# A decoder layer on one core: long-row loads, norms on ScalarE, the last tile's FFN in halves, and a new order

## The edit

- **Loads.** Tensors that are needed together are laid out side by side on the host and loaded by one DMA with one long row per partition: Wq, bq/bv, a small table and xT of batch 0 (`first`); the latent keys; W_qr with W_kr; Wo with bo repeated on 128 rows; the context with the rope tables. The order of the loads is new.
- **T1, T2.** The 192 rows of w_kc_q were two halves of 96 partitions; they are now 128 rows of all heads and 64 rows of two halves of the heads stacked on 128 partitions. T1 follows.
- **Norms.** `norm_1` and `norm_2` (the product with 1/root) move from VectorE to ScalarE. For the third norm the mean comes from an added column of tern3 (its row sums) in the O3 matmul, and the sum of squares from a Square activation on ScalarE; GpSimd scales it. `bn_stats` and `bn_aggr` go.
- **Last tile.** Z, tanh, both gates, gain, maximum, rounding, HT and its copy run as two halves of 512 columns for tile 15.
- **Q** has three buffers, before two. The arctanh series on GpSimd is 8 terms at once instead of a chain of 18 steps.
- **Order.** The lists of all engines and several PSUM banks are new; the first list has 13 warm-up matmuls before T2, before 27, and the end has 40, before 36.

```diff
-            sp.dma_start(wqT1[:], a["wqT1"]).then_inc(ld_q, 16)
-            sp.dma_start(bqv[:], a["bqv"]).then_inc(ld_q, 16)
-            sp.dma_start(xT[:, 0], a["xT"][:, 0]).then_inc(ld_xT[0], 16)
-            sp.dma_start(lat_k_raw, a["latT"]).then_inc(ld_lat, 16)
-            sp.dma_start(lat_v_raw, a["lat"]).then_inc(ld_lat, 16)
-            sp.dma_start(ctx_sb[:], a["ctxT"]).then_inc(ld_ctx, 16)
-            sp.dma_start(rope_sb[:], a["rope"]).then_inc(ld_ctx, 16)
-            sp.dma_start(wqrT, a["wqrT"]).then_inc(ld_T1, 16)
-            sp.dma_start(wkrT, a["wkrT"]).then_inc(ld_T1, 16)
-            for u in range(2):
-                sp.dma_start(wkcqT[u], a["wkcqT"][u]).then_inc(ld_T2, 16)
-            sp.dma_start(woT1[:], a["woT1"]).then_inc(ld_wo, 16)
-            sp.dma_start(bo_row[:], a["bo"].to_broadcast([P, D])).then_inc(ld_wo, 16)
+            sp.dma_start(first[:, 0:KD * D + 2 * KD + 2 * TERMS + KD * SEQ], a["first"]).then_inc(ld_q, 16)
+            sp.dma_start(lat_raw, a["lat"]).then_inc(ld_lat, 16)
+            sp.dma_start(region_r[:], a["wqkr"]).then_inc(ld_T1, 16)
+            sp.dma_start(xT[:, 1], a["xT"][:, 1]).then_inc(ld_xT[1], 16)
+            sp.dma_start(region_c[:, 0:(H + PAIRS) * HK], a["wkcqT"]).then_inc(ld_T2, 16)
+            sp.dma_start(wo_bo[:], a["wo_bo"]).then_inc(ld_wo, 16)
             sp.dma_start(wv1, a["wv1"]).then_inc(ld_wv, 16)
-            sp.dma_start(xT[:, 1], a["xT"][:, 1]).then_inc(ld_xT[1], 16)
+            sp.dma_start(xT[:, 2], a["xT"][:, 2]).then_inc(ld_xT[2], 16)
+            sp.dma_start(ctx_rope[:], a["ctx_rope"]).then_inc(ld_ctx, 16)
...
             def T1_(u, *freed):
...
-                        mm = pe.matmul(ps_T1[u][0:QH, h * DC:(h + 1) * DC],
-                                       wqrT[rows, c, u * QH:(u + 1) * QH], wkrT[rows, c, :],
-                                       start=True, stop=True)
+                        dst = (ps_T1[0][:, h * DC:(h + 1) * DC] if u == 0 else
+                               ps_T1[1][rows, e * 512 + c * DC:e * 512 + (c + 1) * DC])
+                        mm = pe.matmul(dst, wqrT[rows, c, 0:P] if u == 0 else wqrT[rows, c, P:DCQ],
+                                       wkrT[rows, c, :], start=True, stop=True)
             def T2_(*freed):
...
-                           T1[u][:, h * DC:(h + 1) * DC], wkcqT[u][:, h, :],
+                           T1[1][rows, c * DC:(c + 1) * DC] if u else T1[0][:, h * DC:(h + 1) * DC],
+                           wkcqT[1][rows, c, :] if u else wkcqT[0][:, h, :],
...
-            warm(9, wide[0]); Q(0); warm(4, wide[0], p_warm, 1); L1(0)
-            warm(5, wide[0], p_warm, 2); L1(1, a_L1, 1); warm(5, wide[0], p_warm, 3)
-            T1_(0, a_L1, 2); T1_(1, p_warm, 4); warm(4, wide[1], a_T1, 1); T2_()
-            PT1(0, a_T1, 2); Q(1, a_Q, 1); WB(); T2T(a_T2k, 1); L1(2, p_warm, 5); WF(a_Q, 2)
+            warm(9, wide[0]); Q(0); warm(4, wide[0], p_warm, 1); L1(0); T1_(0)
+            T1_(1, p_warm, 2); L1(1, a_L1, 1); Q(1, a_Q, 1); T2_(a_T1, 2); WB(a_Q, 2)
+            L1(2, a_L1, 2); PT1(0, a_T2k, 1); T2T(a_T1, 1); WF(); A_(0, a_PT1, 1)
...
+            def norm_1(n):                       # ScalarE; before a VectorE tensor_scalar
+                act.wait_ge(g_rt1, n + 1)
+                since(act, p_X1T, n - 5)
+                since(act, v_y2, n - 5)
+                act.activation(x1[n % 6], y1_row[:, 0:D], ACT.Copy, scale=root1[:]).then_inc(a_ln1, 1)
+            def norm_2(n):                       # ScalarE; before a VectorE tensor_scalar
+                act.wait_ge(g_rt2, n + 1)
+                since(act, v_y3, n - 3)
+                since(act, g_xg, n - 3)
+                since(act, a_sqx, n - 3)
+                act.activation(x2[n % 4], y2_row[:, 0:D], ACT.Copy, scale=root2[:]).then_inc(a_ln2, 1)
+            def square_3(n):                     # ScalarE
+                act.wait_ge(v_lm3, n + 1)
+                act.wait_ge(v_y3, n + 1)
+                act.activation(junk_3, y3_row, ACT.Square, bias=less_mean3[:], accum_out=var3[:]
+                               ).then_inc(a_sq3, 1)
             def root_3(n):                       # GpSimd
-                pool.wait_ge(v_bn3, n + 1)
+                pool.wait_ge(a_sq3, n + 1)
+                pool.tensor_scalar(spread3[:], var3[:], 1.0 / D, LN_EPS, ALU.mult, ALU.add
+                                   ).then_inc(g_sp3, 1)
+                pool.wait_ge(g_sp3, n + 1)
                 pool.tensor_tensor(root3[:], spread3[:], minus_half[:], ALU.pow).then_inc(g_rt3, 1)
             def residual_3(n):                   # VectorE
...
+                dve.tensor_scalar(less_mean3[:], ps_O3[:, D:D + 1], dq3[:, n % 2:n % 2 + 1], -1.0 / D,
+                                  ALU.mult, ALU.mult).then_inc(v_lm3, 1)
                 dve.scalar_tensor_tensor(y3_row, ps_O3[:, 0:D], dq3[:, n % 2:n % 2 + 1], x2[n % 4],
                                          ALU.mult, ALU.add).then_inc(v_y3, 1)
-            def moments_3(n):
-                dve.wait_ge(v_y3, n + 1)
-                dve.bn_stats(stats[:], y3_row).then_inc(v_st3, 1)
-                dve.wait_ge(v_st3, n + 1)
-                dve.bn_aggr(moments[:], stats[:]).then_inc(v_mom3, 1)
-                dve.wait_ge(v_mom3, n + 1)
-                dve.tensor_scalar(spread3[:], moments[:, 1:2], LN_EPS, None, ALU.add
-                                  ).then_inc(v_bn3, 1)
...
+            def sums_3():                        # VectorE, once
+                dve.wait_ge(c_tern, 3)
+                link(dve.tensor_reduce(sums3[:], tern3[:, :, 0:D], AX, ALU.add))
+                dve.tensor_copy(tern3[:, :, D], sums3[:]).then_inc(c_tern, 1)
...
-            largest_h(14); norm_3(12); scale_h(14); gate_1(15); gate_2(15); residual_3(13)
+            scale_h(14); gate_1(15, 0); gate_2(15, 0); norm_3(12); gate_1(15, 1); gate_2(15, 1)
+            residual_3(13); largest_h(15, 0); largest_h(15, 1); scale_h(15); norm_3(13)
```

More of the change, by code:

```diff
@@ L26 @@
 TOPK = 4
+QRING = 3
+TERMS = 8
 DC, RR, DCQ, HK = 64, 64, 192, 128
-QH = DCQ // 2
 FF = 1024
@@ L98, in decoder_layer @@
         x3 = [region_q[:, 3200 + k * D:3200 + (k + 1) * D] for k in range(2)]
+        junk_3 = region_q[:, 3712:3712 + D // 2].bitcast(BF16)
         region_c = sb("region_c", [P, 2 * H * HK])
-        wkcqT = [region_c[0:QH, u * H * HK:(u + 1) * H * HK].rearrange("p (h k) -> p h k", h=H)
-                 for u in range(2)]
+        wkcqT = [region_c[:, 0:H * HK].rearrange("p (h k) -> p h k", h=H),
+                 region_c[:, H * HK:(H + PAIRS) * HK].rearrange("p (c k) -> p c k", c=PAIRS)]
         woTx = region_c[:, :].rearrange("p (h d) -> p h d", h=H)
@@ L115, in decoder_layer @@
         region_t = sb("region_t", [P, 2 * WIDE])
-        T1 = [region_t[0:QH, u * WIDE:(u + 1) * WIDE] for u in range(2)]
-        w_raw = [region_r[:, :], region_t[:, :], w3_raw[:].rearrange("p c d -> p (c d)")]
-        QT = [sb(f"QT_{k}", [P, KD, SEQ]) for k in range(2)]
+        T1 = [region_t[:, 0:WIDE], region_t[:, WIDE:WIDE + PAIRS * DC]]
+        w_raw = [region_r[:, :], region_t[:, :], w3_raw[:]]
+        QT = [sb(f"QT_{k}", [P, KD, SEQ]) for k in range(QRING)]
         Ls = [sb(f"Ls_{k}", [P, WIDE]) for k in range(2)]
@@ L167, in decoder_layer @@
         ch = sb("ch", [P, 3])
+        peaks = sb("peaks", [P, 2])
         dq3 = sb("dq3", [P, 2])
[L169 to L170 removed]
+        sums3 = sb("sums3", [P, FC])
+        less_mean3 = sb("less_mean3", [P, 1])
+        var3 = sb("var3", [P, 1])
         spread3 = sb("spread3", [P, 1])
@@ L189, in decoder_layer @@
         ps_O3 = small[1]
-        ps_T2 = wide[2]
+        ps_T2 = wide[0]
         ps_T2T = wide[2]
-        ps_WF = small[1]
-        ps_WB = small[0]
-        ps_S3 = small[1]
+        ps_WF = small[0]
+        ps_WB = small[1]
+        ps_S3 = small[0]
         ps_Z = (wide[2], wide[1])
-        ps_B = (wide[1], wide[2], wide[0], wide[2])
+        ps_B = (wide[1], wide[2], wide[1], wide[0])
         ps_V = (wide[2], wide[2])
-        ps_T1 = (wide[1], wide[0])
+        ps_T1 = (wide[2], wide[0])
         ps_A = (wide[0], wide[2])
-        ps_C = (wide[2], wide[2])
+        ps_C = (wide[0], wide[2])
+        ps_Z_last = (wide[1], wide[0])
+        ps_HT_last = (wide[1], small[0])
         def low_halves(ap):
@@ L208, in decoder_layer @@
         hT16 = ps_HT[:, 0:FF // 2].bitcast(F16)
+        hT16_last = [bank[:, 0:FF // 2].bitcast(F16) for bank in ps_HT_last]
         xqT16 = ps_XQT[:, 0:D].bitcast(F16)
@@ L244, in since, with columns, inner, nth @@
                 eng.wait_ge(sem, count)
+        def columns(half):
+            return slice(0, FF) if half is None else slice(half * FF // 2, (half + 1) * FF // 2)
+        def inner(w, half):
+            return ps_Z[w] if half is None else ps_Z_last[w]
+        def nth(n, half):
+            return n + 1 if half is None else n + 1 + half
         def heads(ap):
@@ L327, in T2_ @@
                 bank_of(*freed)
```

(60 more changed lines are left out.)

600 lines of the change are left out of this document (304 added, 296 removed).

## The program it belongs to

```python
# attention 1: 16 heads of 16, latent keys L = 64
Q = x @ Wq.T + bq;  V = x @ Wv.T + bv
topk, idx = top_k(Q . latent / 4, 4);  w = softmax(topk)
x = layernorm(x + (w @ latent[idx] + V) @ Wo.T + bo)
# cross-attention: 16 heads, K = 128, DC = 64, DCQ = 192, R = 64
q_big = (x @ Wq.T) @ w_kc_q;  q_r = q_big @ W_qr;  k_r = rope(ctx) @ W_kr
attn = softmax(q_r . k_r)
x = layernorm(x + ((attn @ rope(ctx)) @ w_kc_kv) @ Wo.T)
# FFN, 256 -> 1024 -> 256; bit(x, w, g) = quant8(g * rmsnorm(x)) @ ternary(w).T
# ternary(w) = round(tanh(w / mean|w|)) * arctanh(mean|w|)
h = silu(bit(x, w1, g1)) * bit(x, w2, g2)
x = layernorm(x + bit(h, w3, g3))
```

## The kernel as it stood

| | |
|---|---|
| time, median of 3 | 367.8 us (362.32 to 368.04) |
| profiled execution, its own time | 366.7 us |
| span of its trace | 364.8 us |
| PE busy | 335.7 us (92%), 2549 matmul records |
| DVE busy | 311.2 us (85%), 776 |
| ACT busy | 261.4 us (72%), 467 |
| POOL busy | 247.4 us (68%), 223 |
| DMA | 17.58 MB in 6597 packets, 3680 of them under 2 KB |

### Its profile

How to read it: one execution, slowest core, us unless ns; L and a number is a source line. 1 busy time by engine, 2 the same in 40 slices (tenths; PEclk the granted TensorE clock), 3 DMA queues, 4 the chain that set the end, 5 groups by cost and what they waited for, 6 DMA issues and landing times.

```text
span 364.8 us, 7459 instructions
## 1 busy us (share of the span) xinstructions
PE 335.7 (92%) x2549; PEld 249.6 (68%) x2549; DVE 311.2 (85%) x776; ACT 261.4 (72%) x467; POOL 247.4 (68%) x223
## 2 busy tenths in 40 slices
PE   8889998997799879999899989899999999998684
PEld 4587785785677557777677767677877778666342
DVE  2763467699979999989989999999999898998984
ACT  2536898972758549867889778578998588688762
POOL 3263725679976588794984959478879746768551
PEclk9969999999989999999999999999999999999999
DMA  7999920000000000000000000000000000000001
GB/s 214 237 364 362 368 109 2 0 3 1 2 0 2 1 3 0 2 0 17 6 11 16 1 1 2 16 15 3 2 14 3 14 16 0 16 16 14 5 27 44
DMA packets 6597, 17.58 MB, mean 48 GB/s; under 512 B 864, under 2 KB 3680, under 8 KB 5728
## 3 DMA queue, kind: packets, MB, share of 16 engines
q1 hardware_dynamic: 6560, 17.11, 13.9%
HBM read 15.01 MB, written 2.10 MB: 47 GB/s over the span
## 4 chain that ended last, share of the span: by engine, by line
PE 43%; DVE 19%; POOL 18%; issue 12%; DMA 4%; ACT 2%; SPq 1%; POOLq 0%; DVEq 0%; ACTq 0%
PE wide L501 6%; PE small L539 6%; DMA region_c<-in_wkcqT 4%; PE wide L560 3%; PE wide L485 3%; PE wide L516 3%; POOL region_c L1344 3%; PE wide L434 3%; PE wide L422 2%; DVE m L997 2%; PE small L457 2%; POOL P L1320 2%; PE wide L334 2%; POOL Ls L1300 2%; PE wide L527 2%
## 5 line engine op out<-in xcount | busy, mean ns | idle before, releaser
L539 PE MATMUL small<-V_sb,PT_sb 128*128 128x256 f32 x256 | 58.7, 382 | 1.5 <-DVE y_row L1028 1.5
L539 PEld LDWEIGHTS small<-V_sb,PT_sb 128*128 128x128 f32 x256 | 47.6, 190 | 9.7 <-DVE y_row L1028 2.3
L1285 POOL TENSOR_TENSOR Ls<-Ls,m 128x1024 f32<-128x1024 f32 x16 | 31.4, 1961 | 28.2 <-DVE mask L1011 28.2
L501 PE MATMUL wide<-B_sb,x1T 128*128 128x512 f32 x192 | 49.6, 407 | 0.0
L1344 POOL TENSOR_TENSOR region_c<-region_c,region_q 128x1024 f32<-128x1024 f32 x16 | 33.2, 2072 | 16.4 <-DVE region_c L1135 13.6
L501 PEld LDWEIGHTS wide<-B_sb,x1T 128*128 128x128 f32 x192 | 35.5, 188 | 9.8 <-issue 1.4
L1292 POOL TENSOR_TENSOR mask<-mask,r 128x1024 f32<-128x1024 f32 x16 | 31.5, 1967 | 15.4 <-DVE r L1020 15.4
L1300 POOL TENSOR_TENSOR Ls<-Ls,mask 128x1024 f32<-128x1024 f32 x16 | 38.0, 2372 | 2.7 <-ACT Ls L753 2.0
L997 DVE MAX8 m<-Ls 128x8 f32<-128x64 f32 x256 | 33.9, 208 | 4.8 <-ACT Ls L740 4.7
L1320 POOL TENSOR_TENSOR P<-P,r 128x1024 f32<-128x1024 f32 x16 | 32.1, 2007 | 8.6 <-DVE r L1075 8.6
L560 PE MATMUL wide<-tern,region_k 128*128 128x512 bf16 x128 | 31.8, 379 | 0.9 <-ACT region_k L837 0.7
(11 more groups left out here) (177 smaller groups left out, 882.2 us busy)
## 6 DMA issues: line engine op xcount, KB each, us to landing
xT<-in_xT SPq DMA_DIRECT2D x8, 256.0 KB, 8.8
region_q<-in_wqx SPq DMA_DIRECT2D x1, 2048.0 KB, 17.7
region_c<-in_woTx SPq DMA_DIRECT2D x1, 2048.0 KB, 7.3
out_x<-region_q SPq DMA_DIRECT2D x16, 128.0 KB, 1.7
region_c<-in_wkcqT SPq DMA_DIRECT2D x2, 768.0 KB, 12.6
region_r<-in_w1T SPq DMA_DIRECT2D x1, 1024.0 KB, 11.0
region_t<-in_w2T SPq DMA_DIRECT2D x1, 1024.0 KB, 13.0
w_raw<-in_w3T SPq DMA_DIRECT2D x1, 1024.0 KB, 15.0
```

Source lines behind the costliest of these rows:

```text
L501: mm = pe.matmul(ps_L2[:, r * 512:(r + 1) * 512], x1T[:, u, k, :], B_sb[:, s, w, k, r * 512:(r + 1) * 512], start=(u == w == k == 0), stop ...
L539: mm = pe.matmul(ps_O2[:, 0:D], PT2_sb[:, c, :], V_sb[:, c, :], start=(c == 0), stop=(c == PAIRS - 1))
L1285: pool.tensor_tensor(heads(Ls[n % 2][:]), heads(Ls[n % 2][:]), over_heads(m8[:, :, 0:1]), ALU.subtract).then_inc(g_d1, 1)
```

## A guess before measuring

The prediction took TensorE's wait for the T2 weights to bound the opening, and TensorE and VectorE together the middle. Sum: 367.8 - 6 (opening) - 4 (middle) - 1 (end) = about 357 us, range 349 to 364.

## On the chip

Change in run time: -4.1%.

The changed kernel takes 349.55 us (median of four, 349.29 to 349.95) against 367.33 us before (median of four, 362.32 to 368.04): 17.8 us less, ratio 0.959 with a 95% interval of 0.949 to 0.969. Its profiled execution took 349.3 us, with a span of 347.6 us.

The account below looks back on a forecast made before the run.

Parts of the forecast that it names:

- the term for the middle: Middle: with VectorE relieved, TensorE wins back 4 us of its gaps of about 10 us between 80 and 200 us.
- The T2 weights land at about 13 us instead of 19.5: Opening: five loads instead of eleven, in long rows at an estimated 300 GB/s, bring these weights at about 13 us.
- The term of 6 us: Opening: T2 starts some 6 us earlier and most of that stays, as TensorE is nearly gapless behind T2.
- Fourteen warm-up matmuls fewer: Opening: T2 starts some 6 us earlier with Q(1) already done and fourteen fewer TensorE matmuls on zeros.
- its rival: Opening part: clock stays low with fewer warm-up matmuls; with norms queuing, about 371 us; no separate chance given.
- Long rows bring weights early: Opening: about 3.5 MB instead of 3.9 MB up to the T2 weights, in long rows, at 300 GB/s instead of 228.
- VectorE loses 28 us: Middle: both norms and the batch statistics leave VectorE, some 28 us; it gains about 4 us, ScalarE takes about 22.
- The reason given for 4 instead of 10: Middle: part of TensorE's waits between 80 and 200 us are for GpSimd and ScalarE, so only 4 us return.
- The strongest way to the other side: Norms and squares queue behind ScalarE evictions, 32 norms each 0.5 us later, clock low in opening: about 371 us.
- The end, 1 us: End: halves overlap gain and maximum on the last tile, perhaps 2 us; the third moment's longer way gives back half.

## Review

### Why the prediction held, and where its terms were off

The main cause of the 17.8 us is the work taken off VectorE. With norms 1 and 2 put back on VectorE alone the changed kernel takes 356.7 us instead of 349.6, 7.2 us more; with only these norms moved in the kernel before it takes 359.0 us instead of 365.8, 6.8 us less; and the third norm's moments put back on VectorE cost 3.3 us. The opening is the second cause: the product that ends the set-up begins at 27.0 us instead of 34.1, 7.1 us earlier. The middle, from that product to the last matmul of the cross-attention, gained 9.2 us by the trace, the end 0.9.

The prediction said 357 us, in a range of 349 to 364, with a sum of 6 us for the opening, 4 for the middle and 1 for the end. The time fell at the range's lower end, some 7 us under the figure, and the term for the middle is most of that. Point by point:

- **The T2 weights land at about 13 us instead of 19.5, and T2 starts 6 us earlier.** They landed at 14.2 us and T2 started 4.2 us earlier, at 15.35 us, right behind other matmuls. The term of 6 us was near the 7.1 measured, partly by luck. Q of batch 1, 1.7 us, had been done ahead of T2, as the prediction said. And T2 was 1.2 us shorter (5.88 us instead of 7.07), which it did not say. Two effects are in these 1.2 us: the clock did not fall (granted 1.00 from 15 to 30 us, 0.77 before), and the new form of T2 on 128 partitions is slower. In the changed kernel with short rows and the old form, T2 took 3.74 us at the full clock, 2.1 us less than the new form. So the clock was worth 3.3 us and the form cost 2.1; the prediction had neither in its sum.
- **Fourteen warm-up matmuls fewer.** In the changed kernel this did no harm, but it is no gain by itself. With the long rows and 128 partitions alone the kernel before became slower, 371.9 us, as T2 now waited for ScalarE's copy of T1. With that copy first and the 14 warm-up matmuls taken out as well it took 367.9 to 373.8 us: in the trace TensorE stood at 1.2 GHz from 15 to 30 us and T2 took 10.05 us. That is the low clock which the prediction named only in its rival. The changed kernel escaped it because T1, L1 of tile 1 and Q of batch 1 stand where the warm-up matmuls stood. With two gaps of 1.2 us put back ahead of T1 the changed kernel takes 353.8 us, with the same gaps filled with warm-up matmuls 351.1: 2.6 us for the clock alone. The Trainium skill (TensorE: Matmul & The Clock Gate, A second HAM failure mode: psum-queue depth-cycling) describes a kernel in which short idle times between groups of matmuls, repeated, made the clock swing between its two levels. These traces agree in that short gaps were enough, with T1 at 5.58 us behind two bare gaps and 3.08 us behind filled ones; they show one fall, and no swing.
- **Long rows bring weights early.** Right. With every tensor in a load of its own and T1 and T2 on 96 partitions the changed kernel takes 353.1 us, 3.6 us more. The T2 weights then land at 21.5 us instead of 14.2, and T2 starts 6.2 us later, as its weights arrive; 2.1 us of that come back in the faster form of T2. Long rows with T2 left in its old form were not run.
- **VectorE loses 28 us, and TensorE can win back its gaps of about 10 us between 80 and 200 us, in part: 4 us.** The mechanism held: VectorE's busy time fell by 24.2 us, which is the 28 less the 4 of new small operations. The size was too small by half, as the middle gave 9.2 us. The step that failed is the limit to the gaps between 80 and 200 us. Within them TensorE's idle time fell from 9.8 to 5.0 us, by 4.8, near the 4 forecast. In the rest of the middle it fell from 4.5 to 1.9 us, by 2.6, which the sum left out. The other 1.8 us are less busy time of TensorE, in which a spell at the low clock before has a part (granted 0.96 from 80 to 120 us, after 1.00); how much is not shown. The reason given for 4 instead of 10 was wrong too, so that the 4.8 are partly luck: of the waits of TensorE that the trace of before lists between 80 and 200 us, 9.1 us named VectorE, 0.6 GpSimd and none ScalarE.
- **The strongest way to the other side: norms queue behind ScalarE's long evictions.** It did not come. ScalarE went from 72% to 81% busy and the norms moved alone brought 6.8 us, in ScalarE's old list. But TensorE's waits that name ScalarE did rise, from 0.2 to 2.4 us.
- **The end, 1 us.** 0.9 us by the trace; the halves of the last tile were not run apart, so how the halves and the longer way of the third moment share it stays open. So does what the third buffer for Q and the shorter arctanh series do.

Undone one by one in the changed kernel, norms, moments and rows (with the form of T2) cost 7.2, 3.3 and 3.6 us, 14.1 together. Each of these is uncertain by some 1.5 us, since the changed kernel was not run again beside them. By the two faster executions of before, 362.3 and 366.9 us, the whole is 15.0 us and not 17.8, so the remainder lies between 0.9 and 3.7 us. It fits the order of the opening and the end: putting L1 of tile 1 back ahead of T1, with bare gaps, cost 4.2 us. But one-by-one costs need not add up.

### What to carry to other kernels

When two engines are both above 90%, count the gaps of the one on the critical path over its whole span, and read which engine its waits name: here 13.2 of 14.0 us in the middle named VectorE, and each microsecond off VectorE's busy time brought about 0.4 us. A load that lands earlier is worth only what the next wait behind it leaves; look where the copy that stands between stands in its engine's list. Take warm-up matmuls away only where real work takes their place. And where a change alters a matmul's form together with its load, time the form by itself: here the load's gain hid a T2 that was 2.1 us slower.

### What the runs showed of the hardware

Two gaps of 1.2 us on TensorE, 1.2 us of matmuls apart, were followed by a granted clock of 1.2 GHz: in the changed kernel with the two gaps bare T1 took 5.58 us instead of 3.08. The clock also goes with the scatter: that kernel took 354.6 and 355.0 us where the mean granted clock was 0.986 and 0.987, and 352.8 and 353.0 us where it was 0.992. The changed kernel, with 0.995 to 0.999, spread over 0.7 us in four runs, the kernel before over 5.7 us.

Norm 2, a product of 128x256 f32 with one number per row, took 354 ns on VectorE and 507 ns on ScalarE in the median, but 593 and 508 ns in the mean. On VectorE two of its 16 instances took 1.99 and 2.38 us; each began while a GpSimd product ran and ended some 0.15 us after it. On ScalarE the longest took 533 ns. Of the 18.3 us that norms 1 and 2 took on VectorE, 32 instances of 0.35 us would be 11.2 us (an estimate); so some 7 us of the load that the change took off VectorE were such long instances. That GpSimd's product holds up VectorE's fits these records; no run tested it. The Trainium skill (Trainium Architecture — The Big Picture, The five engines, in one table) has simple arithmetic as what ScalarE is not for, VectorE being up to about three times faster per element; the medians agree in direction, VectorE being 1.4 times faster here. The move paid all the same, because VectorE was the busier engine.
